# Two-layer graph network on one core: more tiles fetched row by row, through buffers of their own

## The chip, the cores and the metric

One core of a Trainium2 chip runs the whole program. The metric is the device time of one execution in microseconds. The profile is one more execution of the same program, recorded on the chip; its times are microseconds from its first instruction.

## What is computed

`x` has 12500 nodes with 256 features. 200000 edges go from `src` to `dst`, sorted by `dst`. Both layers sum the source rows of each node's edges, add the node's own row, and apply two dense products; at the end the input is added and each row is normalized.

```python
def gin_agg(h, src, dst, eps, n):
    return (1.0 + eps) * h + segment_sum(h[src], dst, n)

h = gin_agg(x, src, dst, eps1, n)          # [12500, 256]
h = relu(h @ W1a + b1a)                    # 512
h = relu(h @ W1b + b1b)                    # 512
h = gin_agg(h, src, dst, eps2, n)          # [12500, 512]
h = relu(h @ W2a + b2a)
out = layernorm(x + h @ W2b + b2b)         # [12500, 256]
```

All of it is in float32. In the kernel W2a is applied to the hidden rows before they are stored, so that layer 2 gathers and sums rows of `hidden` = relu(...) @ W2a.

## The kernel before

**Windows and rounds.** The edge list is cut into 112 windows of 14 tiles of 128 edges; four windows make a round, 28 rounds a layer. For a tile, POOL issues one indirect DMA (line 506) that gathers 128 rows of the table (`x` in layer 1, 1 KB a row; `hidden` in layer 2, 2 KB a row) into `rows`, a ring of 4 windows of slots in layer 1 and of 2 in layer 2. DVE builds a one-hot matrix per tile (line 906), and PE multiplies it with the gathered rows (line 618) into one PSUM bank per window. Two tiles of each window are split into a high and a low part by ACT (lines 753 and 756) and DVE (line 995) and multiplied by line 631; the next window uses the last of them again (line 604). DVE adds the nodes' own rows (`window_z`, line 954). Two windows are a half; per half PE transposes z (line 648) and makes the dense products (lines 659 and 684), ACT copies the transposes (`zT` at line 764, `hT` at line 767) and the products (lines 773 and 781), and in layer 2 DVE adds `resid` and takes the statistics (lines 968 to 982) and ACT scales (lines 786 and 790, `normalize`).

**The fetched tile.** In every round but a layer's first and last (26 of 28), one tile, number 11 of window 3, is not gathered by POOL. SP and ACT fetch its 128 rows with one plain DMA each:

```python
FETCH_J, FETCH_T = WINS - 1, TILES - 3
SP_CHUNKS = (20, 20, 20, 20)
ACT_CHUNKS = (8, 16, 8, 16)
```

`fetch_rows` (line 324) loads the byte addresses of a chunk's rows from `fetch_at` into registers (one load, line 321) and issues one DMA per row (line 331). There is one buffer `fetched`, one index row `fetch_idx` and one address row `fetch_at`. DVE makes `fetch_at` from `fetch_idx` at the start of a round (line 1026), when the tile of the round before has been used. PE waits for all 128 rows on 8 semaphores.

**Order of the work.** Each engine's program is one loop over the middle rounds with the first and last round written out. The order on SP, which issues all plain loads and stores, is by hand. In `round_steps` (line 451) it waits for windows 2 and 3 of the round before (line 380) and loads their indices, waits for `fetch_at_ready`, fetches 20 rows, waits for `z_done` of the round before, loads the own rows (`own_load`, lines 385 and 370), stores window 0 (lines 391 to 399), in layer 2 loads `resid`, fetches 20 rows, stores window 1, loads the indices of windows 0 and 1 of the next round behind two waits of line 380, fetches 20 rows, stores window 2, fetches 20 rows, stores window 3. ACT's order is in `half_steps` (line 797): after the split of a half's first window it fetches 8 rows (in layer 1 after the `hT` products), at the half's end 16 rows. POOL's is in `gather_window` (line 492): per window a wait for its indices, per group of tiles a wait for the ring's slots (lines 501 and 503), then one gather per tile.

`general` is a branch for graphs that don't fit the windows; it isn't taken here.

Of the kernel before, what the change touches and what calls it, by code (L numbers as in the profile page):

```python
# [68 lines left out]
SP_ROWS = sum(SP_CHUNKS)  # L69
EARLY = 4  # L70
# [19 lines left out]
def build(nc, x, src, dst, src_tiles, dst_tiles, w1a, b1a, w1b, b1b, w2a, b2a, w2b, b2b, eps1, eps2, out):  # L90
    ctx = ExitStack()
    with ctx:
# [100 lines left out]
        src_loaded = [sem(f"src_loaded{j}") for j in range(WINS)]  # L193
        dst_loaded = [sem(f"dst_loaded{j}") for j in range(WINS)]
# [3 lines left out]
        fetch_idx_in = sem("fetch_idx_in")  # L198
        fetch_at_ready = sem("fetch_at_ready")
        fetch_landed = [sem(f"fetch_landed{k}") for k in range(P // ROWS_SEM)]  # L200
# [90 lines left out]
        FIRST, STEADY, LAST = range(3)  # L291

        def gathered(kind, j, t):

            if kind == LAST and j == WINS - 1:
                return t < LAST_TILES
            return not (kind == STEADY and j == FETCH_J and t == FETCH_T)

        def gathers_in(layer, kind, slot, to=WINS):
            return sum(slot_of(layer, j, t) == slot and gathered(kind, j, t) for j in range(to) for t in range(TILES))  # L300

        def gathers_to(layer, r, kind, j, t):

            slot, r0 = slot_of(layer, j, t), layer * ROUNDS
            count = layer * (gathers_in(0, FIRST, slot) + (ROUNDS - 2) * gathers_in(0, STEADY, slot)
                             + gathers_in(0, LAST, slot)) + gathers_in(layer, kind, slot, j + 1)
            if kind != FIRST:
                count += gathers_in(layer, FIRST, slot) + (r - r0 - 1) * gathers_in(layer, STEADY, slot)
            return 16 * count

        def fetches_to(r, layer):
            return r - 2 * layer
# [11 lines left out]
        def fetch_rows(eng, kind, p0, n, layer):  # L324
# [3 lines left out]
            starts = load_regs(kind, fetch_at[0:1, p0:p0 + n], (N_NODES - 1) * row,  # L328
# [9 lines left out]
        def _(sp):  # L338
# [10 lines left out]
            for j in range(EARLY):  # L349
                load_src(j, j)  # L350
# [712 lines left out]
```

## Time and profile before

| | |
|---|---|
| median of 3 runs | 3933.92 us (3930.18 to 3940.58) |
| the profiled execution's own time | 3924.95 us |
| its span, first to last instruction | 3923.2 us |
| granted TensorE clock, mean | 0.986 of full |
| instructions | 60407 |
| HBM read and written | 681.49 MB and 44.04 MB |

How to read the rows further down: an engine's busy time counts its own instructions alone. Waiting, branching, register loads and issuing plain DMAs belong to its sequencer and are marked with a q (SPq, ACTq). On POOL an indirect DMA counts as busy, as POOL makes its descriptors itself. PE is the matmuls, PEld the weight loads beside them. In a list of waits, the name behind the arrow is what ended the wait; "issue" means that the engine waited for nothing that the profile shows. In a timeline, the square bracket holds the idle time before the instruction.

### The profile page before, as it was taken

To read this page: it belongs to the slowest core of one execution; us is meant where nothing else is said; L and a number is where in the kernel's file an instruction comes from. 1 tells how busy PE (TensorE), PEld (TensorE's weight loads), DVE (VectorE), ACT (ScalarE), POOL (GpSimd) and SP (SyncE) were. 2 spreads that over 40 slices of the span, in tenths; PEclk is the share of its full clock that TensorE was granted. 3 is DMA by queue.
4 is the path that set the end of the run, shared out by engine and by line. 5 is a ranking of instruction groups with operands and counts; after the bars stand their busy time and mean duration, and the time that the engine had idled before them with its cause. 6 is when DMAs were issued, how large, how long until landed. Compare 5 with 4: busy or idle time off the path is not lost.

```text
span 3923.2 us, 60407 instructions
## 1 busy us (share of the span) xinstructions
PE 3539.7 (90%) x12080; PEld 2133.7 (54%) x12080; DVE 1253.8 (32%) x4742; ACT 825.9 (21%) x1676; POOL 2930.8 (75%) x3083
## 2 busy tenths in 40 slices
PE   5998999899999988999889999999999999999998
PEld 4776667666666666766634444444444444444444
DVE  3222222222222222222223334343333434334343
ACT  1221222222222221222212122122121212122121
POOL 7777777777777777777567777777777777777776
PEclk9999999999999999999999999999999999999999
DMA  5444444444444444444368787787878778787886
GB/s 154 135 129 133 129 131 128 128 132 128 134 128 131 128 126 134 128 134 127 106 206 253 237 254 238 242 248 236 253 238 252 237 239 250 237 253 238 247 242 203
DMA packets 359815, 726.19 MB, mean 185 GB/s; under 512 B 131686, under 2 KB 178698, under 8 KB 359780
## 3 DMA queue, kind: packets, MB, share of 16 engines
q0 software_dynamic: 196736, 604.57, 52.0%
q1 hardware_dynamic: 154322, 114.25, 9.5%
q10 hardware_dynamic: 8722, 7.00, 0.6%
q14 instruction: 25, 0.20, 0.0%
q8 instruction: 10, 0.16, 0.0%
HBM read 681.49 MB, written 44.04 MB: 185 GB/s over the span
## 4 chain that ended last, share of the span: by engine, by line
POOL 65%; issue 21%; PE 9%; DMA 2%; POOLq 1%; ACTq 1%; DVE 0%; ACT 0%; SPq 0%; DVEq 0%
POOL rows L506 65%; PE a_ps L659 3%; PE sum_ps L618 3%; PE b_ps L684 2%; DMA rows<-hidden,src_idx 1%; DMA rows<-in_x,src_idx 1%; POOLq L503 1%; DMA before_cut<-in_dst 0%; PE sum_ps L631 0%; POOLq L504 0%; PE t_ps L648 0%; ACTq L331 0%; ACT zT L764 0%; ACTq L733 0%; POOLq L553 0%
## 5 line engine op out<-in xcount | busy, mean ns | idle before, releaser
L618 PE MATMUL sum_ps<-rows,onehot 128*128 128x256 f32 (+1 forms) x5260 | 1910.2, 500 | 192.8 <-DMA rows<-hidden,src_idx 95.1
L506 POOL DMA_INDIRECT rows<-hidden,src_idx x1537 | 1463.7, 952 | 500.9 <-issue 497.6
L506 POOL DMA_INDIRECT rows<-in_x,src_idx x1537 | 1465.7, 954 | 470.5 <-issue 463.0
L618 PEld LDWEIGHTS sum_ps<-rows,onehot 128*128 128x128 f32 x5260 | 940.5, 190 | 1043.4 <-DMA rows<-hidden,src_idx 520.2
L906 DVE TENSOR_SCALAR onehot<-iota,dst_rel 128x128 fp32r<-128x128 f32 x3375 | 697.2, 299 | 8.0
L954 DVE SCALAR_TENSOR_TENSOR z<-own,own_scale,sum_ps 128x256 f32<-128x256 f32 (+1 forms) x224 | 137.5, 614 | 1506.6 <-PE sum_ps L631 1493.0
L659 PE MATMUL a_ps<-aT,w1b_s 128*128 128x256 f32 x1792 | 396.0, 379 | 0.6 <-ACT aT L773 0.6
L684 PE MATMUL b_ps<-w2a_s,hT 128*128 128x512 f32 x896 | 393.8, 592 | 0.6 <-ACT hT L773 0.6
L659 PEld LDWEIGHTS a_ps<-aT,w1b_s 128*128 128x128 f32 x1792 | 340.4, 190 | 47.2 <-ACT aT L773 1.0
L684 PEld LDWEIGHTS b_ps<-w2a_s,hT 128*128 128x128 f32 x896 | 170.2, 190 | 191.3 <-issue 187.5
L659 PE MATMUL a_ps<-zT,w1a_s 128*128 128x256 f32 x896 | 228.8, 413 | 38.5 <-ACT zT L764 38.5
L995 DVE TENSOR_TENSOR low<-rows,a_ps 128x512 fp32r<-128x512 f32 x222 | 149.9, 686 | 272.8 <-ACT a_ps L756 272.8
L767 ACT ACTIVATE hT<-t_ps,b2a_s 128x256 f32<-128x256 f32 x224 | 94.2, 471 | 666.4 <-PE t_ps L648 666.4
L753 ACT ACTIVATE high<-rows 128x512 fp32r<-128x512 f32 x333 | 206.5, 620 | 80.2 <-DMA rows<-hidden,src_idx 80.2
L684 PE MATMUL b_ps<-w2b_s,hT 128*128 128x256 f32 x896 | 223.3, 392 | 0.0
L659 PEld LDWEIGHTS a_ps<-zT,w1a_s 128*128 128x128 f32 x896 | 175.3, 206 | 84.1 <-ACT zT L764 53.1
L631 PE MATMUL sum_ps<-high,onehot 128*128 128x256 f32 (+1 forms) x444 | 215.8, 496 | 0.0
L648 PE MATMUL t_ps<-ident,z 128*128 128x128 f32 x672 | 122.2, 298 | 100.3 <-DVE z L954 80.9
L995 DVE TENSOR_TENSOR low<-rows,t_ps 128x512 fp32r<-128x512 f32 x111 | 75.9, 684 | 391.6 <-ACT t_ps L756 391.5
L684 PEld LDWEIGHTS b_ps<-w2b_s,hT 128*128 128x128 f32 x896 | 161.0, 189 | 54.5 <-issue 37.2
L968 DVE TENSOR_TENSOR staged<-b_ps,resid 128x256 f32<-128x256 f32 x112 | 47.5, 424 | 419.7 <-DMA resid<-in_x 366.0
L773 ACT ACTIVATE hT<-a_ps,b1b_s 128x256 f32<-128x256 f32 x224 | 106.3, 474 | 333.8 <-PE a_ps L659 333.8
(72 smaller groups left out, 1477.3 us busy)
## 6 DMA issues: line engine op xcount, KB each, us to landing
fetched<-in_x SPq DMA_DIRECT2D x2080, 1.0 KB
fetched<-hidden SPq DMA_DIRECT2D x2080, 2.0 KB
hidden<-staged SPq DMA_DIRECT2D x112, 256.0 KB, 2.3
own<-hidden SPq DMA_DIRECT2D x112, 256.0 KB
rows<-in_x,src_idx POOLq DMA_INDIRECT x1537, 2.8
rows<-hidden,src_idx POOLq DMA_INDIRECT x1537, 4.0
fetched<-in_x ACTq DMA_DIRECT2D x1248, 1.0 KB
fetched<-hidden ACTq DMA_DIRECT2D x1248, 2.0 KB
```

The costliest lines, as they stand in the source:

```text
L506: pool.indirect_dma_start(out=rows_at(layer, j, t, t + 1), out_offset=None, in_=table[layer][0:N_NODES, :], in_offset=bass.IndirectOffsetO ...
L618: mm = nc.tensor.matmul(into, onehot[:, j % 2, 1 + t, :].bitcast(F32), tile, start=(t == 0 and not shared), stop=(cut_short and t == LAST_ ...
L631: mm = nc.tensor.matmul(into, onehot[:, j % 2, 1 + t, :], part(tile, layer, j, t, t + 1), start=False, stop=last)
L648: mm = nc.tensor.transpose(into[:, j * P:(j + 1) * P], z[:, j0 + j, k * P:(k + 1) * P], ident[:, :])
L659: mm = nc.tensor.matmul(a_ps[:, m % 2, 0:NODES_H], w[:, k, m * P:(m + 1) * P], inT[:, k, :], start=(k == 0), stop=(k == blocks - 1))
L684: mm = nc.tensor.matmul(into, hT[:, k, j * P:(j + 1) * P], w_last[layer][:, k, :], start=(k == 0 and layer == 0), stop=(k == MB - 1))
L753: nc.scalar.activation(part(high, layer, j, t0, t1).rearrange(form, t=t1 - t0), here, ACT.Copy).then_inc(high_done, 1)
L767: nc.scalar.activation(hT[:, k, :], t_ps[:, k % 2, 0:NODES_H], ACT.Relu, bias=b2a_s[:, k:k + 1]).then_inc(t_read, 1)
L773: nc.scalar.activation(to[:, m, :], a_ps[:, m % 2, 0:NODES_H], ACT.Relu, bias=bias[:, m:m + 1]).then_inc(a_read, 1)
L906: nc.vector.tensor_scalar(onehot[:, slot, t, :], iota[:, :], dst_rel[:, slot, t:t + 1], None, ALU.is_equal).then_inc(onehot_built, 1)
L954: nc.vector.scalar_tensor_tensor(out=z[:, j, 0:F], in0=own[:, j, 0:F], scalar=own_scale[:, layer:layer + 1], in1=sum_ps[:, j % 2, 0:F], op ...
L995: nc.vector.tensor_tensor(part(low, layer, j, t0, t1).rearrange(form, t=t1 - t0), rows_at(layer, j, t0, t1).rearrange(form, t=t1 - t0), hi ...
```

## The change

Three tiles per two rounds are fetched in layer 1 (window 2 of an odd round, windows 1 and 3 of an even one) and four in layer 2 (windows 1 and 3 of both), always tile 11. Each has its own buffer, index row, address row and semaphores (4 per buffer, 32 rows each). All loops run over pairs of rounds, 13 pairs in place of 26 rounds. SP fetches rows 0 to 75 of each tile in layer 1 and 0 to 59 in layer 2, in eight equal pieces per pair; a piece follows the order of STREAM, in which the tile (0, 1) is that of the next pair. ACT fetches the rest, 4, 8 and 27 rows per half in layer 1, 28 and 40 in layer 2. No register load covers more than 16 rows. The first pair's tile 0 is fetched by SP alone before the loop. The indices of a whole round come in two DMAs (src and dst) instead of eight, into two buffers by turns, issued one round ahead without waits of their own; those of rounds 0 and 1 are loaded at the start. DVE computes a tile's `fetch_at` right after the window that used its buffer.

```diff
-FETCH_J, FETCH_T = WINS - 1, TILES - 3
+PAIRS = (ROUNDS - 2) // 2
+FIRST, ODD, EVEN, LAST = range(4)
+PARITY = [0, 1, 0, 1]
+FETCHED = (((ODD, 2), (EVEN, 1), (EVEN, 3)), ((ODD, 1), (ODD, 3), (EVEN, 1), (EVEN, 3)))
+FETCH_T = TILES - 3
+BUFFERS = max(len(f) for f in FETCHED)
+STREAM = (((1, 0), (2, 0), (0, 1)), ((1, 0), (2, 0), (3, 0), (0, 1)))
-ROWS_SEM = 16
-SP_CHUNKS = (20, 20, 20, 20)
-ACT_CHUNKS = (8, 16, 8, 16)
-EARLY = 4
+ROWS_SEM = 32
+SP_ROWS = (76, 60)
+SP_STEPS = 8
+ACT_CHUNKS = ((4, 8, 27), (0, 28, 40))
+MOST_REGS = 16
...
-        fetched = sb("fetched", [P, F_HID])
-        fetch_idx = sb("fetch_idx", [1, P], I32)
-        fetch_at = sb("fetch_at", [1, P], I32)
+        fetched = sb("fetched", [P, BUFFERS, F_HID])
+        fetch_idx = sb("fetch_idx", [1, BUFFERS, P], I32)
+        fetch_at = sb("fetch_at", [1, BUFFERS, P], I32)
-        src_idx = sb("src_idx", [P, WINS, TILES], I32)
-        dst_idx = sb("dst_idx", [P, WINS, 1 + TILES], I32)
+        src_idx = sb("src_idx", [P, 2, WINS * TILES], I32)
+        dst_idx = sb("dst_idx", [P, 2, 1 + WINS * TILES], I32)
...
-            return not (kind == STEADY and j == FETCH_J and t == FETCH_T)
+            return not (t == FETCH_T and (kind, j) in FETCHED[layer])
...
+        def shares(layer, p0, n, lo, hi):
+
+            of = [(b, later, p) for b, later in STREAM[layer] for p in range(p0, p0 + n)][lo:hi]
+            for b, later in STREAM[layer]:
+                ps = [p for tile, _, p in of if tile == b]
+                for k in range(0, len(ps), MOST_REGS):
+                    yield b, later, ps[k], len(ps[k:k + MOST_REGS])
...
+                def fetch_first():
+
+                    sp.wait_ge(fetch_at_ready, starts_to(layer, 0, 0))
+                    sp.nop(nofuse=True)
+                    for p0 in range(0, P, MOST_REGS):
+                        fetch_rows(sp, mybir.EngineType.SP, 0, p0, MOST_REGS, layer)
+
+                def fetch_step(k, i, ends):
+
+                    n = len(FETCHED[layer]) * SP_ROWS[layer]
+                    for b, later, p0, rows_n in shares(layer, 0, SP_ROWS[layer], k * n // SP_STEPS, (k + 1) * n // SP_STEPS):
+                        if ends and later:
+                            continue
+                        if p0 == 0:
+                            sp.wait_ge(fetch_at_ready, starts_to(layer, i + later, b))
+                            sp.nop(nofuse=True)
+                            if not (ends or later):
+                                load_fetch_idx(b, i + 1, layer)
+                                if (b, later) == STREAM[layer][0]:
+                                    load_fetch_idx(0, i + 1, layer)
+                        fetch_rows(sp, mybir.EngineType.SP, b, p0, rows_n, layer)
+
+                def round_steps(rd, ends=False):
+
+                    r = rd.r
+                    steady = rd.kind in (ODD, EVEN)
+                    k = 0 if rd.kind == ODD else SP_STEPS // 2
+                    if steady:
+                        fetch_step(k, rd.pair, ends)
                     sp.wait_ge(z_done, r * WINS)
                     sp.nop(nofuse=True)
                     own_load(r, layer)
+                    if rd.kind != LAST:
+                        load_src(r + 1 - r0, 1 - PARITY[rd.kind])
+                        load_dst(r + 1 - r0, 1 - PARITY[rd.kind])
+                    elif layer == 0:
+                        load_src(0, 0)
+                        load_dst(0, 0)
                     store_windows(r - 1, (0,), layer)
                     if layer:
                         load_nodes(resid, F_OUT, x, (r - 1) * WINS, range(2, 2 + WINS), layer, resid_loaded)
+                    if steady:
+                        fetch_step(k + 1, rd.pair, ends)
                     store_windows(r - 1, (1,), layer)
+                    if steady:
+                        fetch_step(k + 2, rd.pair, ends)
                     store_windows(r - 1, (2,), layer)
+                    if steady:
+                        fetch_step(k + 3, rd.pair, ends)
                     store_windows(r - 1, (3,), layer)
...
-                pool.wait_ge(src_loaded[j], 16 * r + 16)
+                if j == 0:
+                    pool.wait_ge(src_loaded[PARITY[rd.kind]], idx_loads_to(layer, rd))
...
-                with pool.Fori(first + 1, last) as r:
+                with pool.Fori(0, PAIRS) as i:
+                    for rd in pair_rounds(layer, i):
+                        for j in range(WINS):
+                            gather_window(layer, j, rd)
...
                     if layer == 0:
                         relu_product(h, aT, b1a_s, 0)
-                        split_high(a, r, kind)
+                        split_high(a, rd)
+                        if steady:
+                            fetch_chunk(0, q, rd.pair, ends)
                         relu_product(h, hT, b1b_s, MB)
-                        if fetching:
-                            fetch_chunk(0 if j0 else 2)
+                        if steady:
+                            fetch_chunk(1, q, rd.pair, ends)
                         copy_products(h, j0, stores_before)
-                        split_high(b, r, kind)
+                        split_high(b, rd)
                     else:
-                        split_high(a, r, kind)
-                        if fetching:
-                            fetch_chunk(0 if j0 else 2)
+                        split_high(a, rd)
+                        if steady:
+                            fetch_chunk(1, q, rd.pair, ends)
                         normalize(h, j0)
-                        split_high(b, r, kind)
-                    if fetching:
-                        fetch_chunk(1 if j0 else 3)
+                        split_high(b, rd)
+                    if steady:
+                        fetch_chunk(2, q, rd.pair, ends)
...
+                def fetch_start(b, i):
+
+                    dve.wait_ge(fetch_idx_in[b], 16 * fetches_to(layer, i, b))
+                    nc.vector.tensor_scalar(fetch_at[:, b, :], fetch_idx[:, b, :], float(F * 4), None, ALU.mult
+                                            ).then_inc(fetch_at_ready, 1)
...
+                        sums(rd, j, result=result)
+                        if (rd.kind, j) in FETCHED[layer] and not ends:
+                            fetch_start(FETCHED[layer].index((rd.kind, j)), rd.pair + 1)
```

## Rows read from the trace of the kernel before

**Rows 1.** The page: busy time of each engine; one of the two instruction queues.
```profile
PE 3539.7 (90%) x12080; PEld 2133.7 (54%) x12080; DVE 1253.8 (32%) x4742; ACT 825.9 (21%) x1676; POOL 2930.8 (75%) x3083
...
q14 instruction: 25, 0.20, 0.0%
```

**Rows 2.** The page, part 4: the chain that ended last, by engine and by line.
```profile
POOL 65%; issue 21%; PE 9%; DMA 2%; POOLq 1%; ACTq 1%; DVE 0%; ACT 0%; SPq 0%; DVEq 0%
```

**Rows 3.** Groups of POOL, layer 1 and layer 2: shapes, count | busy, mean ns | idle before.
```profile
L506 POOL DMA_INDIRECT rows<-in_x,src_idx x1537 | 1465.7, 954 | 470.5 <-issue 463.0 <-PE sum_ps L618 4.9 <-DMA src_idx<-in_src_tiles 2.4
...
L506 POOL DMA_INDIRECT rows<-hidden,src_idx x1537 | 1463.7, 952 | 500.9 <-issue 497.6 <-PE sum_ps L631 3.1 <-PE sum_ps L618 0.3
```

**Rows 4.** Timeline of POOL: layer 2's first gather, the last gather: start, us, idle before.
```profile
1970.99 0.94 POOL L506 DMA_INDIRECT rows<-hidden,src_idx  x1 [32.60 <-issue]
...
3902.03 0.95 POOL L506 DMA_INDIRECT rows<-hidden,src_idx  x1 [0.30 <-issue]
```

**Rows 5.** Windows of the steady parts: length, busy by engine, clock, DMA share, GB/s.
```profile
600.00:1600.00 1000.00, 913.54 (x3698) 673.32 (x3698) 257.56 (x1055) 219.95 (x434) 757.75 (x795) 0.97 0.45 130
2200.00:3600.00 1400.00, 1287.71 (x3557) 599.73 (x3555) 538.75 (x1920) 289.23 (x607) 1060.52 (x1114) 1.00 0.80 244
```

**Rows 6.** Waits, 600 to 1600 and 2200 to 3600: us in total, times, longest.
```profile
PE sum_ps L618 <- DMA rows<-in_x,src_idx: 47.8, 89, 0.8
...
DVE staged L968 <- DMA resid<-in_x: 290.4, 21, 15.4
...
PE sum_ps L618 <- DMA rows<-hidden,src_idx: 58.1, 131, 1.3
```

**Rows 7.** Timeline of SP at the start of a round of layer 2.
```profile
2532.82 6.46 SPq L331 DMA_DIRECT2D fetched<-hidden  x20
...
2544.74 2.36 SPq L370 DMA_DIRECT2D resid<-in_x  x4
```

**Rows 8.** Line 321 on ACT: one load for 8 rows; then 2200 to 3600 (ns min/median/max).
```profile
L321 ACTq TENSOR_LOAD <-fetch_at x1: 723/723/723, 2499.1 to 2499.1; - x1
...
L321 ACTq TENSOR_LOAD <-fetch_at x81: 712/1188/1550, 2212.0 to 3594.9; - x81
```

**Rows 9.** Waits of SP's queue, the whole run and 2200 to 3600.
```profile
SPq L380 <- PE sum_ps L631: 1262.8, 168, 26.8
...
SPq L380 <- PE sum_ps L631: 398.9, 41, 13.8
```

**Rows 10.** Timeline of ACT in layer 2, a round.
```profile
2499.90 0.51 ACTq L331 DMA_DIRECT2D fetched<-hidden  x1
...
2509.06 0.20 ACT L786 ACTIVATE std<-var_eps 128x2 f32<-128x2 f32 x1 [7.93 <-DVE var_eps L977]
...
2515.69 5.37 ACTq L331 DMA_DIRECT2D fetched<-hidden  x16
2531.64 0.84 ACT L767 ACTIVATE hT<-t_ps,b2a_s 128x256 f32<-128x256 f32 x2 [16.21 <-PE t_ps L648]
...
2557.61 0.20 ACT L786 ACTIVATE std<-var_eps 128x2 f32<-128x2 f32 x1 [22.07 <-DVE var_eps L977]
```

**Rows 11.** Timeline of ACT early in layer 1.
```profile
92.80 0.60 ACT L764 ACTIVATE zT<-t_ps 128x512 f32<-128x512 f32 x1 [7.72 <-PE t_ps L648]
...
116.68 5.34 ACTq L331 DMA_DIRECT2D fetched<-in_x  x16
123.98 0.60 ACT L764 ACTIVATE zT<-t_ps 128x512 f32<-128x512 f32 x1 [7.71 <-PE t_ps L648]
```

**Rows 12.** DMA view: ACT's queue, 2200:3600; gathers in 2521.2:2531, 2567.4:2573.9, 2540.2:2550 (us to landing).
```profile
q10 hardware_dynamic: 1933, 1.98, 0.5%
...
rows<-hidden,src_idx POOLq DMA_INDIRECT x8, 3.7
...
rows<-hidden,src_idx POOLq DMA_INDIRECT x6, 4.1
...
rows<-hidden,src_idx POOLq DMA_INDIRECT x8, 6.6
```

More of the change, by code:

```diff
@@ L27 @@
 from concourse import mybir
+from collections import namedtuple
 from contextlib import ExitStack
@@ L311, in fetches_to, with gathers_to @@
-        def fetches_to(r, layer):
-            return r - 2 * layer
+            return sum(slot_of(layer, j, t) == slot and gathered(layer, kind, j, t) for j in range(to) for t in range(TILES))
+        def gathers_to(layer, rd, j, t):
+            slot = slot_of(layer, j, t)
+            in_pair = [gathers_in(n, ODD, slot) + gathers_in(n, EVEN, slot) for n in range(2)]
+            count = layer * (gathers_in(0, FIRST, slot) + PAIRS * in_pair[0] + gathers_in(0, LAST, slot))
+            count += gathers_in(layer, rd.kind, slot, j + 1)
+            if rd.kind != FIRST:
+                count += gathers_in(layer, FIRST, slot) + rd.pair * in_pair[layer]
+            if rd.kind == EVEN:
+                count += gathers_in(layer, ODD, slot)
+            return 16 * count
@@ L823, in _, with round_halves @@
+                    if steady:
+                        fetch_chunk(2, q, rd.pair, ends)
+                def round_halves(rd, ends=False):
+                    half_steps(2 * rd.r - 1, 2, rd, rd.r - 1, ends)
+                    half_steps(2 * rd.r, 0, rd, rd.r, ends)
+                first, last = first_round(layer), last_round(layer)
                 for j in range(HALF):
-                    split_high(j, first, FIRST)
+                    split_high(j, first)
                 if layer == 0:
@@ L834, in _ @@
+                with act.Fori(0, PAIRS - 1) as i:
+                    for rd in pair_rounds(layer, i):
+                        round_halves(rd)
+                for rd in pair_rounds(layer, PAIRS - 1):
+                    round_halves(rd, ends=True)
+                round_halves(last)
+                h = 2 * last.r + 1
                 copy_transposes(h)
@@ new lines, in _ @@
+                first, last = first_round(layer), last_round(layer)
+                for b in range(len(FETCHED[layer])):
+                    fetch_start(b, 0)
+                for j in range(WINS):
+                    sums(first, j, reused=(layer == 1),
+                         result=(2 * first.r, 0, first.r, resid_batches(first.r)) if j == HALF else None)
+                with dve.Fori(0, PAIRS - 1) as i:
+                    for rd in pair_rounds(layer, i):
+                        round_sums(rd, ends=False)
@@ L1030, in _ @@
+                for rd in pair_rounds(layer, PAIRS - 1):
+                    round_sums(rd)
+                round_sums(last)
                 if layer:
-                    result_half(2 * last + 1, 2, last, 16 * N_WIN)
+                    result_half(2 * last.r + 1, 2, last.r, 16 * N_WIN)
 _INS = ['x', 'src', 'dst', 'src_tiles', 'dst_tiles', 'L0_gnn_W1a', 'L0_gnn_b1a', 'L0_gnn_W1b', 'L0_gnn_b1b', 'L0_gnn_W2a',
```

276 lines of the change are left out of this document (135 added, 141 removed).

## The prediction

> **What bounds the kernel now.** I read the page first. POOL is busy 2930.8 of 3923.2 us and PE 3539.7 [rows 1], so by busy share PE looks like the bound. The chain that ended last says otherwise: POOL's gathers (L506) hold 65% of it, and another 21% is "issue" [rows 2]. The POOL groups of the two layers explain that share: 1537 gathers per layer, each busy 954 or 952 ns, and an idle before each that almost nothing ends but "issue" (463.0 of 470.5 us, 497.6 of 500.9) [rows 3]. One gather therefore costs POOL (1465.7 + 470.5 − 2.4) / 1537 = 1.258 us in layer 1 (2.4 is the first wait for indices). In layer 2, (1463.7 + 500.9 − 32.6) / 1537 = 1.257 us, where 32.6 is the pause between the layers [rows 3, 4]. Neither value contains a wait for anybody. A round has 55 gathers, so 69.2 and 69.1 us. The windows of the steady parts agree: 795 gathers in 1000 us, 1114 in 1400 [rows 5]. PE is busy 91% and 92% there, so it has some 6.0 us and 5.5 us a round to spare; its waits name the gathered rows, 47.8 us in 14.5 rounds of layer 1 and 58.1 us in 20.3 rounds of layer 2 [rows 5, 6]. PE follows the gathers; it doesn't drive them.
>
> **The change, part by part.**
>
> *Gathers removed.* Before, one tile per middle round is fetched row by row, 26 per layer. After, layer 1 fetches 39 and layer 2 fetches 52. POOL loses 13 gathers in layer 1 and 26 in layer 2: 13 × 1.258 + 26 × 1.257 = 16.4 + 32.7 = **49.0 us**, on the chain, if POOL stays the pace. Rounds become 68.5 us and 67.9 us on average. The pause of 32.6 us between layers and the 21.2 us behind the last gather at 3902.03 [rows 4] have no fetch in them and stay.
>
> *SP.* It now issues 1.5 × 76 = 114 and 2 × 60 = 120 rows a round instead of 80. Twenty rows take 6.46 us [rows 7], 0.323 each. A register load for 16 rows takes ACT 1.19 us and one for 8 takes 0.72 [rows 8]; I take that for SP as well, and by the same slope 1.4 for its old 20-row loads and 0.96 for 12. Layer 2 adds 40 × 0.323 = 12.9 us and 8 × 1.15 − 4 × 1.4 = 3.6 us of loads, and loses six index issues of about 0.4 us: +14 us a round. Before, SP waited 398.9 us in 20.3 rounds at its index waits (L380) [rows 9], 19.7 us a round, so 5.7 us stay, or 4.5 against the shorter round. Layer 1 adds about 13 against 1262.8 / 56 = 22.5 us a round over the whole run [rows 9]. Cost nothing; if that cover were gone, the own rows would come late and DVE's z with them. Stores, fetch waits and own_load queue behind each other there, but a tile's buffer is free again one window after it is used, some 30 us or more before its next rows must be complete.
>
> *Order on SP.* The first fetch piece of a round stood between fetch_at and own_load: fetch from 2532.82, own behind it, resid from 2544.74 [rows 7], and DVE waited up to 15.4 us for resid (290.4 us over the stretch) [rows 6]. Now that piece belongs to a tile whose buffer was freed long ago, so it can be issued before the round's z_done. Own and resid go out some 8 us earlier. ACT's Sqrt at 2557.61 comes 22 us after the split [rows 10] because of that resid; it should now follow its own fetch rows instead. This gives no time by itself, as POOL is the pace, but it makes room on ACT.
>
> *ACT, layer 2.* It issues 136 rows a round instead of 48, in pieces of 28 and 40 per half. This is the tight place. Sixteen rows take 5.37 us, 0.336 each [rows 10]. The 28 cost 9.4 + 1.19 + 0.96 = 11.6 us; before, the first of its rows went at 2499.90, behind a 0.72 load [rows 8, 10], so they would run from 2499.1 to 2510.7, some 1.6 us behind the Sqrt's old time in that half (2509.06 [rows 10]). The 40 cost 13.4 + 1.19 + 1.19 + 0.72 = 16.5 us. Their load stands where that of 2515.69 stood, at 2514.5, which a landing gathered tile releases; they end at 2531.0. The next hT copy was at 2531.64 and with one gather less it is due at about 2531.2 (a half is 33.9 us). So 0.2 us are left. A lateness up to the 2 us that PE can spare per half is absorbed by PE's idle time, and POOL may run almost two windows ahead of PE, so I cost it at nothing. Its bounds: nothing at the low end; at the high end each of five loads at the longest 1.55 us [rows 8], 1.8 us a half, 52 halves, less what PE spares, so about 25 us.
>
> *ACT, layer 1.* 27 rows close a half instead of 16: 9.1 + 1.19 + 0.9 = 11.2 us from about 115.4 to 126.6, where the zT copy stood at 123.98 in the early phase [rows 11]. While PE is still behind from its late start it will therefore catch up slowly, 34.0 us a half instead of 31.2, against POOL's 34.3. It has most of the layer for it: so nothing, at most 10 us at the layer's end. The four rows that now go out ahead of the hT copies take some 2 us and fit the idle there, which is as long.
>
> *The rest.* Index loads once per round take POOL's three waits and SP's six issues away; POOL's idle before a gather is the same with or without a wait ahead, so 0 (bounds 0 and −5 us). DVE gets one or two fetch_at products a round, 0.2 us each beside long idle; PE waits on 4 semaphores instead of 8 for a fetched tile; both 0. Preloading the first dst indices starts PE some 5 us earlier; POOL does not wait for PE then, so 0. The initial 128 rows on SP (about 52 us per layer) end before their tile is due in round 1: 0.
>
> **Sum.** The profiled execution took 3924.95 us; 3924.95 − 49.0 = 3875.9. It is 9.0 us below the median 3933.92, so the median after should be **3885**.
>
> [...]
>
> **The rivals.**
> (a) *ACT takes the pace in layer 2.* It has 0.2 us to spare in a half. Anything more, a slow load or a pause at the loop's end, makes every hT late and costs PE's spare time first. ACT's loop body grows: each row is a register move and a DMA, 272 rows a pass of two rounds now against 48 a round. In the stretch 2200 to 3600 the DMA view has no instruction queue at all, while the whole run shows 25 such packets on the larger of its two [rows 1], so today's loops run without loading code. If each of 12 passes had to load code once or twice at the nearest price, a landing of 3.7 to 6.6 us [rows 12], of which ACT can win back about 3 us a pass, layer 2 loses some 20 us: 3905. Against it: pauses come once per pass, and PE's spare is 11 us a pass. The Trainium skill, Runtime: NRT & Kernel Launch, Instruction fetch mechanics, says that a taken branch whose target is outside the small window of instructions held (32 KiB for most engines) must fetch it first; by that rule ACT and SP, with some 600 instructions a pass, would pause in every pass, and no row of the kernel before shows such a loop on them.
> (b) *One DMA engine becomes the bound; the case on the other side.* Each fetched row is a single data packet: ACT's queue moved its some 970 rows with 1933 packets, data and semaphore, in 0.5% of 16 engines over 1400 us, 0.115 us a row [rows 12]. If all rows go through one engine, that engine carries its share of the rest, 0.80 × 69.1 − 0.9 = 54.4 us a round [rows 5], plus 14.7 us before: 69.1 of 69.1. After, 53.5 + 29.4 = 83 us a round, 14 more than before, 26 times: 3885 + 33 + 364 = about 4280. From 67.9 us of real load it costs, from 69.7 the kernel is slower than before. Against it: an engine that full would delay each gather's landing, and gathers land in 3.7 us with no row in flight, 4.1 us with both queues issuing, but 6.6 us when own and resid move [rows 12]. The packet times overlap, then. [...]
> (c) *SP takes the pace in layer 2.* By the sum above its work is 67.9 − 4.5 = 63.4 us a round, in a fixed order behind z_done and the stores. If the new pieces cost it 5.7 us more a round than I sum (each tile's first piece waits for fetch_at, each piece stands ahead of own or of a store), own rows come late, z and PE with them, and a round stays at 69 us. Layer 1, with 10 us to spare, keeps its 16 us: 3918. For: SP is the second tightest queue. Against: own_load now stands ahead of three of the four pieces, not behind one, and POOL may run on while PE waits.
>
> **How the numbers follow.** What a measurement can tell here is about 0.3%, 11.8 us. The forecast (3885, own range 3874 to 3896 from runs that spread 10 us and a POOL cost known to 0.3%) gets 0.70; (a) with 3896 to 3912 gets 0.13; (c) 0.07; (b) 0.06 with any price; 0.04 is for a larger gain. Range 3872 to 3912, which leaves out (b), (c) and little of (a). Faster by over 0.3%: 0.70 + 0.13 + 0.04 and a third of (c), 0.89. Within 0.3%: the rest of (c), 0.05. Slower: (b), 0.06.
>
> **What would show it.** POOL: 1524 and 1511 gathers, still 1.257 us each with "issue" before them, rounds of 68.5 and 67.9 us. PE busy 92 to 94% in the steady parts. DVE's wait for resid gone. SP's waits small but there. ACT's hT idle in layer 2 near zero, and the rows of its large piece ending just at the copy. Wrong if POOL shows idle ended by PE or ACT, if gathers land later than 5 us on median, or if instruction packets appear in the middle of a layer with gaps on ACT beside them.

## The result and the profile after

The changed kernel takes **4280.24 us** (median of 4 runs, 4253.98 to 4282.82), the kernel before 3936.99 (4 runs beside it): 1.0859 times as long, 95% interval 1.0813 to 1.0905. The forecast was 3885, a gain of 49 us; it is a loss of 343. The profiled execution took 4281.67 us, its span is 4279.9. The page of the kernel after, its busy line, the instruction queue, the chain by engine and by line, and POOL's two groups:

```profile
PE 3563.2 (83%) x12080; PEld 2298.4 (54%) x12080; DVE 1253.5 (29%) x4765; ACT 823.8 (19%) x1676; POOL 2901.2 (68%) x3044
...
q14 instruction: 365, 2.99, 0.2%
...
SPq 36%; PE 34%; issue 13%; ACTq 13%; ACT 1%; DMA 1%; POOL 1%; DVE 1%; POOLq 0%; DVEq 0%
SPq L366 18%; PE a_ps L718 17%; SPq L356 13%; PE b_ps L743 9%; ACTq L366 9%; PE sum_ps L677 7%; ACTq L356 3%; SPq L409 2%; SPq L428 1%; POOL rows L563 1%; ACT zT L824 1%; ACT t_ps L816 0%; SPq L434 0%; PE sum_ps L662 0%; SPq L381 0%
...
L563 POOL DMA_INDIRECT rows<-hidden,src_idx x1511 | 1442.0, 954 | 687.2 <-issue 490.7
L563 POOL DMA_INDIRECT rows<-in_x,src_idx x1524 | 1457.9, 957 | 657.7 <-issue 426.8
```

POOL has the 1511 and 1524 gathers that the prediction counted, and one gather is as busy as before, 954 and 957 ns against 952 and 954 [rows 3]. But it idles 687.2 and 657.7 us where it idled 500.9 and 470.5, and the chain no longer runs through it: 65% POOL has become 36% SP's queue and 34% PE [rows 2]. On SP it lies in the row DMAs (L366) and in L356, the register loads ahead of them, with 13% of the span. Instruction packets went from 25 to 365 [rows 1]. The steady parts, in the columns of rows 5:

```profile
600.00:1600.00 1000.00, 837.44 (x3286) 643.39 (x3285) 224.90 (x936) 196.48 (x388) 667.13 (x699) 0.89 0.40 116
2200.00:3600.00 1400.00, 1178.24 (x3285) 608.86 (x3284) 497.37 (x1780) 266.51 (x560) 980.96 (x1029) 0.92 0.75 228
```

In layer 1 POOL now makes a gather every 1.431 us (699 in 1000 us, where there were 795), in layer 2 one every 1.361 us (1029 in 1400 us, where there were 1114). With 54.5 and 54 gathers a round that is 78.0 and 73.5 us, against the 68.5 and 67.9 forecast: 26 × 9.5 + 26 × 5.6 = 393 us, all but 2 us of the distance from 3885 to 4280. (This sum by windows is rough: POOL runs ahead of PE at the start of layer 1, 159 gathers from 100 to 300 us, and part of that layer's loss shows as a pause between the layers of 70.8 us instead of 32.6.) So both layers lose. The waits, first 600 to 1600 (PE and POOL), then 2200 to 3600 (DVE, PE and POOL), then those of SP's queue in the two stretches (us in total, times, longest):

```profile
PE a_ps L718 <- ACT zT L824: 148.2, 25, 10.6
...
POOL rows L563 <- PE sum_ps L690: 87.8, 25, 3.9
...
DVE staged L1042 <- DMA resid<-in_x: 193.4, 18, 14.2
...
PE t_ps L707 <- ACT hT L827: 178.7, 37, 10.1
...
POOL rows L563 <- PE sum_ps L677: 79.6, 57, 3.8
...
SPq L509 <- DVE z L1028: 91.1, 13, 11.1
...
SPq L509 <- DVE z L1028: 2.6, 1, 2.6
```

Part of POOL's idle time is now ended by PE, 87.8 us in layer 1 and 79.6 in layer 2, which is the first sign by which the prediction was to be called wrong. The two layers are held by different queues. In layer 2 SP waits 2.6 us in 1400: it has no slack at all, where it had 398.9 us of index waits [rows 9]. In layer 1 it still has 91.1 us, 7 a round, while PE waits up to 10.6 us for ACT's zT copy. More of SP's time than forecast goes into the register loads of line 356 (ns min/median/max): one of 13 rows, one of 16 rows some 7 us later, and all of both stretches:

```profile
L356 SPq TENSOR_LOAD <-fetch_at x1: 1248/1248/1248, 1033.8 to 1033.8; - x1
...
L356 SPq TENSOR_LOAD <-fetch_at x1: 3581/3581/3581, 1040.7 to 1040.7; - x1
...
L356 SPq TENSOR_LOAD <-fetch_at x114: 921/2718/3882, 604.3 to 1591.1; - x114
...
L356 SPq TENSOR_LOAD <-fetch_at x151: 1120/1529/3697, 2202.0 to 3590.1; - x151
```

The load at 1033.8 covers rows 44 to 56 of a tile, the one at 1040.7 rows 57 to 72. Three rows more cost 2.3 us more. Sorted by their first row, the 16-row loads of SP fall into two heaps in layer 1: those that start at row 0 or 28 take 1.1 to 1.7 us, those that start at 9, 19, 38, 47 or 57 take 3.6 to 3.9. In layer 2, with loads of 16 and 14 rows, the ones at 0 and 16 take 1.0 to 1.6 us and those at 30 and 46 3.1 to 3.7. A register holds a 4-byte address, so the short loads are those whose first address lies at a multiple of 16 bytes. Every load of the kernel before starts at such a row (0, 20, 40, 60 on SP, 80, 88, 104, 112 on ACT). That gave theory A. The second suspect is ACT's closing piece. Its timeline in one half of layer 1 (start, us, idle before; three of the four aT copies shown):

```profile
1031.70 0.60 ACT L824 ACTIVATE zT<-t_ps 128x512 f32<-128x512 f32 x1 [17.43 <-issue]
1034.46 0.47 ACT L833 ACTIVATE aT<-a_ps,b1a_s 128x256 f32<-128x256 f32 x1 [2.16 <-PE a_ps L718]
1036.17 0.47 ACT L833 ACTIVATE aT<-a_ps,b1a_s 128x256 f32<-128x256 f32 x1 [1.23 <-PE a_ps L718]
1037.88 0.47 ACT L833 ACTIVATE aT<-a_ps,b1a_s 128x256 f32<-128x256 f32 x1 [1.23 <-PE a_ps L718]
...
1056.39 0.60 ACT L841 ACTIVATE staged<-b_ps 128x512 f32<-128x512 f32 x1 [2.84 <-PE b_ps L743]
...
1058.03 10.66 ACTq L366 DMA_DIRECT2D fetched<-in_x  x27
1068.80 0.60 ACT L824 ACTIVATE zT<-t_ps 128x512 f32<-128x512 f32 x1 [10.80 <-issue]
```

The 27 rows end at 1068.7 and the next zT copy follows at 1068.80. The zT copy before it was at 1031.70: 37.1 us for a half that was to take 34.0 (39.0 on average over the stretch). The copies of aT are 1.71 us apart where the kernel before has them 0.86 apart in its quick halves and up to 1.6 in others. PE alone, in three stretches of that half (length, busy, granted clock, DMA share, GB/s):

```profile
1022.00:1031.70 9.70, 0.00 (x0) 0.63 0.68 195
1031.80:1034.40 2.60, 2.05 (x5) 0.50 0.41 113
1042.00:1056.00 14.00, 14.00 (x51) 1.00 0.33 92
```

Here PE stood idle for 9.7 us, waiting for zT, and when its products began the granted clock was 0.50, the 1.2 GHz level; in 1042 to 1056 it was 1.00, the 2.4 GHz level. A late zT thus costs twice, once as waiting and once in the products behind it, which ACT in its turn waits for. (The kernel before has this too in some halves, with less of it: from zT at 1015.19 to the second staged copy at 1038.75 it takes 23.6 us, in the next half 21.9, here 24.7.)

### The profile page after: what moved, and what is told of

Read it like the earlier page. It is cut to its first block, busy times and chain, and to the rows that moved or that the text cites. A ratio compares the mean times of both kernels' runs of the same rounds, so it can differ in the third digit from the quotient of the medians.

```text
span 4279.9 us, 69492 instructions
## 1 busy us (share of the span) xinstructions
PE 3563.2 (83%) x12080; PEld 2298.4 (54%) x12080; DVE 1253.5 (29%) x4765; ACT 823.8 (19%) x1676; POOL 2901.2 (68%) x3044
## 4 chain that ended last, share of the span: by engine, by line
SPq 36%; PE 34%; issue 13%; ACTq 13%; ACT 1%; DMA 1%; POOL 1%; DVE 1%; POOLq 0%; DVEq 0%
SPq L366 18%; PE a_ps L718 17%; SPq L356 13%; PE b_ps L743 9%; ACTq L366 9%; PE sum_ps L677 7%; ACTq L356 3%; SPq L409 2%; SPq L428 1%; POOL rows L563 1%; ACT zT L824 1%; ACT t_ps L816 0%; SPq L434 0%; PE sum_ps L662 0%; SPq L381 0%
## 5 line engine op out<-in xcount | busy, mean ns | idle before, releaser
L563 POOL DMA_INDIRECT rows<-hidden,src_idx x1511 | 1442.0, 954 | 687.2 <-issue 490.7
L563 POOL DMA_INDIRECT rows<-in_x,src_idx x1524 | 1457.9, 957 | 657.7 <-issue 426.8
L677 PE MATMUL sum_ps<-rows,onehot 128*128 128x256 f32 (+1 forms) x5182 | 1794.3, 497 | 26.1 <-DMA rows<-hidden,src_idx 20.2
L677 PEld LDWEIGHTS sum_ps<-rows,onehot 128*128 128x128 f32 x5182 | 1001.5, 195 | 707.7 <-issue 592.3
L718 PE MATMUL a_ps<-zT,w1a_s 128*128 128x256 f32 x896 | 332.9, 552 | 300.7 <-ACT zT L824 300.7
L718 PEld LDWEIGHTS a_ps<-zT,w1a_s 128*128 128x128 f32 x896 | 253.4, 291 | 371.0 <-ACT zT L824 314.0
L707 PEld LDWEIGHTS t_ps<-ident,z 128*128 128x128 f32 x672 | 78.5, 155 | 398.1 <-ACT hT L827 275.9
```

The source lines that it names most:

```text
L563: pool.indirect_dma_start(out=rows_at(layer, j, t, t + 1), out_offset=None, in_=table[layer][0:N_NODES, :], in_offset=bass.IndirectOffsetO ...
L677: mm = nc.tensor.matmul(into, onehot[:, j % 2, 1 + t, :].bitcast(F32), tile, start=(t == 0 and not shared), stop=(cut_short and t == LAST_ ...
L707: mm = nc.tensor.transpose(into[:, j * P:(j + 1) * P], z[:, j0 + j, k * P:(k + 1) * P], ident[:, :])
L718: mm = nc.tensor.matmul(a_ps[:, m % 2, 0:NODES_H], w[:, k, m * P:(m + 1) * P], inT[:, k, :], start=(k == 0), stop=(k == blocks - 1))
```

## The experiments

All take the layers' windows 600:1600 and 2200:3600 as their yardstick. Each ratio is against runs of the kernel before on the same chip, whose median was 3936.99 us beside the result and 3921.05 to 3925.58 beside the experiments. A difference between times of two sets can therefore be off by up to 16 us; the ratios are not. **Theory A**: register loads that start off a multiple of 4 rows are slow and fill SP and ACT. **Theory B**: it is the number of rows, code loading (the longer loops fetching their instructions anew), or the clock.

**The cuts moved.**
```diff
+            lo, hi = ((v + 2) // 4 * 4 for v in (lo, hi))
             of = [(b, later, p) for b, later in STREAM[layer] for p in range(p0, p0 + n)][lo:hi]
```


> The changed kernel with its cuts moved by at most two rows, so that every register load of row addresses starts at a row divisible by 4; nothing else is changed. Theory A (loads that start elsewhere are the cost): SP's loads of 16 rows fall from 3.6 to about 1.2 us, which takes some 10 us a round off SP in layer 1 and 7.7 us in layer 2; rounds fall from 78.0 to 70 us or less and from 73.5 to 70 us or less, 26 of each: about 3960 to 4010 us. Theory B (the number of rows, code loading in the longer loops or the lower clock is the cost): the loads may get shorter, but the time stays above 4200 us.

4032.86 us, ratio 1.0283 (1.0265 to 1.0300): 247 us less than the changed kernel, with one line; in ratios the loss goes from 8.6% to 2.8%. The windows, SP's loads and its wait for z in layer 1, and its wait for z in layer 2:

```profile
600.00:1600.00 1000.00, 869.52 (x3484) 669.83 (x3483) 242.76 (x1008) 205.66 (x406) 712.26 (x748) 0.92 0.42 124
2200.00:3600.00 1400.00, 1263.12 (x3551) 656.21 (x3550) 540.90 (x1941) 287.78 (x607) 1048.57 (x1103) 0.95 0.79 246
```

```profile
L357 SPq TENSOR_LOAD <-fetch_at x124: 532/1024/1622, 609.9 to 1594.1; - x124
...
SPq L510 <- DVE z L1029: 180.7, 14, 18.1
...
SPq L510 <- DVE z L1029: 70.7, 18, 7.2
```

The median load fell from 2.7 to 1.0 us. Layer 2 is at 1.269 us a gather, 68.5 us a round, nearly POOL's pace, and SP waits there again, 70.7 us or 3.5 a round. Layer 1 is at 1.337, 72.9 us a round, so the time stays above theory A's range. SP waits 180.7 us there, 13 a round, so SP isn't the pace. PE keeps waiting for zT (114.4 us in 28 halves).

**On SP alone.** The same line under `if p0 == 0:`.

> The same shift on SP's cuts alone; ACT keeps its cuts as in the changed kernel (27 of its 39-row pieces in layer 1 start off a multiple of 4, none of layer 2 does). Theory A with SP as the pace: nearly all of the gain of the full shift, within 30 us of it. Theory A with ACT's closing piece in layer 1 as a second pace: the gain in layer 2 is the whole one, that in layer 1 is at most half, so some 60 to 120 us above the full shift. Theory B: no change, above 4200 us.

4148.03 us, 1.0571 (1.0553 to 1.0589), 115 us above the full shift, as the second branch has it:

```profile
600.00:1600.00 1000.00, 835.21 (x3299) 642.32 (x3298) 228.56 (x948) 195.93 (x387) 665.48 (x698) 0.90 0.39 116
2200.00:3600.00 1400.00, 1242.25 (x3489) 637.57 (x3488) 526.95 (x1891) 280.75 (x592) 1040.87 (x1091) 0.94 0.78 242
```

Layer 1 has 698 gathers, as with no shift at all (699); layer 2 has 1091 instead of 1029. So SP's slow loads cost time in layer 2 and, as long as ACT is the pace, none in layer 1. There ACT's own slow loads cost: its loads take 6.8 us a half in the changed kernel and 3.5 with all cuts moved.

**The kernel before with slow loads.**
```diff
-SP_CHUNKS = (20, 20, 20, 20)
-ACT_CHUNKS = (8, 16, 8, 16)
+SP_CHUNKS = (19, 19, 21, 21)
+ACT_CHUNKS = (9, 16, 8, 15)
```


> The kernel before with the same number of rows and loads, but cuts of 19, 19, 21, 21 rows on SP and 9, 16, 8, 15 on ACT, so that three of four loads on each queue start off a multiple of 4. Theory A: those loads take 3.5 to 4.2 us on SP instead of 1.2 to 1.4, and 2 to 3.6 us on ACT instead of 0.7 to 1.2; SP has 22 us a round to spare in layer 1 and 5.7 in layer 2, so the time rises by 0 to 60 us. Theory B: the loads stay at 0.7 to 1.4 us and the time at 3925 to 3945 us.

3948.13 us, 1.0063 (1.0046 to 1.0080). The loads of SP and ACT in layer 2, and SP's index wait:

```profile
L321 SPq TENSOR_LOAD <-fetch_at x81: 1612/3916/4686, 2210.6 to 3596.8; - x81
...
L321 ACTq TENSOR_LOAD <-fetch_at x81: 952/1962/4065, 2212.7 to 3599.0; - x81
...
SPq L380 <- PE sum_ps L631: 225.2, 41, 6.8
```

The lengths change by one row at most, and SP's median goes from 1.23 to 3.92 us. ACT's four show that the start decides: 9 rows from row 80 take 0.96 us, but 8 rows from 105 1.92; 15 rows from 113 take 3.40, 16 rows from 89 3.87 (medians), where 16 from a multiple of 4 took 1.20. SP's index wait falls from 398.9 [rows 9] to 225.2 us, 8.6 us a round, and the kernel loses only 27 us: where there is slack, the slow loads eat slack.

**Code loading alone.** The kernel before with SP's loop written out three rounds a pass and ACT's four; SP's part of the edit:
```diff
...
-                with sp.Fori(r0 + 1, r0 + ROUNDS - 2) as r:
-                    round_steps(r, next_fetch=True)
+                with sp.Fori(0, (ROUNDS - 3) // 3) as i:
+                    for k in range(3):
+                        round_steps(i * 3 + r0 + 1 + k, next_fetch=True)
+                round_steps(r0 + ROUNDS - 3, next_fetch=True)
...
```


> The kernel before with SP's loop written out three rounds a pass and ACT's four, some 780 and 700 instructions between two branches instead of 262 and 174 (the changed kernel has 655 and 691); the work in a round is the same. Theory A (code loading is real but small): instruction packets all through the layers and a pause of 3 to 4 us after the branch on each of the two queues, 8 and 6 times a layer, yet a time within 0.5% of the kernel before. Rival (code loading sets the pace): more than 1% slower, over 3970 us.

3920.74 us, 1.0003 (0.9993 to 1.0012), no difference. The instruction queue, and the window of layer 2:

```profile
q14 instruction: 236, 1.93, 0.2%
...
2200.00:3600.00 1400.00, 1284.82 (x3557) 602.65 (x3556) 541.45 (x1929) 289.17 (x607) 1060.32 (x1115) 1.00 0.80 245
```

The code is loaded, 236 packets instead of 25, and the first instruction behind the branch comes 3.4 us (SP) and 2.8 us (ACT, medians) after it instead of 0.2; POOL doesn't notice. The same was done to the kernel of 3912.71 us below, which has the long loops and less slack: four passes of SP's and of ACT's loop written out as one.

> The same kernel as the one with closing pieces of 19 rows, four passes of SP's and of ACT's loop written out as one, so three branches a layer on each instead of twelve; the work is the same and all code is still loaded. If the pauses of 3.0 and 3.4 us behind these branches cost time now that layer 2 has no slack on either queue: up to 9 times 3 us in layer 2, 3885 to 3905 us. If they hide: 3908 to 3918 us. If loading code in a straight run costs more than the pauses: slower than 3918 us.

3915.76 us, 0.9984 (0.9969 to 0.9999), against 0.9971 (0.9959 to 0.9982) of the same kernel not written out. The intervals overlap, and a gain from fewer branches is excluded beyond a few microseconds: the pauses hide there too. So longer loops cause no loss by themselves in a kernel at or near POOL's pace. In the changed kernel, whose queues have no slack, the pauses (3.6 us on SP and 3.2 on ACT, medians, 12 in each layer) were not tested apart. There they may be a share of the loss, by my estimate at most 12 × 3.2 us on ACT in layer 1 and 12 × 3.6 us on SP in layer 2, some 80 us together; the kernels below keep the long loops and lose nothing once the queues have slack.

**ACT's closing piece in layer 1.** Three ways to make it shorter, all with the cuts moved: two tiles instead of three; the same rows placed otherwise; nine rows of a half given to SP.
The first, with 80 rows on SP and pieces of 0, 8 and 16 on ACT:
```diff
-FETCHED = (((ODD, 2), (EVEN, 1), (EVEN, 3)), ((ODD, 1), (ODD, 3), (EVEN, 1), (EVEN, 3)))
+FETCHED = (((ODD, 3), (EVEN, 3)), ((ODD, 1), (ODD, 3), (EVEN, 1), (EVEN, 3)))
...
-STREAM = (((1, 0), (2, 0), (0, 1)), ((1, 0), (2, 0), (3, 0), (0, 1)))
+STREAM = (((1, 0), (0, 1)), ((1, 0), (2, 0), (3, 0), (0, 1)))
...
-SP_ROWS = (76, 60)
+SP_ROWS = (80, 60)
...
-ACT_CHUNKS = ((4, 8, 27), (0, 28, 40))
+ACT_CHUNKS = ((0, 8, 16), (0, 28, 40))
```


> The aligned kernel (4033 us) with layer 1 fetching two tiles in two rounds, 80 rows on SP and 48 on ACT each, as in the kernel before; layer 2 keeps its four tiles and both keep the long loops. Theory A2 (what is left of the loss is ACT's 27-row piece in layer 1, which stands ahead of the zT copies): layer 1 falls from 72.9 to 69.1 us a round or so, layer 2 stays at 68.5, about 3905 to 3925 us, a little faster than before. Rival (what is left is code loading or the clock in the long loops): layer 1 keeps 71 us or more a round and the time stays above 3970 us.

The second:
```diff
-ACT_CHUNKS = ((4, 8, 27), (0, 28, 40))
+ACT_CHUNKS = ((4, 16, 19), (0, 28, 40))
```


> The aligned kernel with the same rows, but ACT's pieces in layer 1 are 4, 16 and 19 rows of a half instead of 4, 8 and 27: eight rows leave the piece ahead of the zT copies for the place ahead of the staged copies, where ACT waits 3.8 us for PE. Theory A2: a half of layer 1 falls from 36.4 us by 2 to 3 us to POOL's 34.3, the time to 3920 to 3950 us. Rival (ACT's whole work or the long loops set the pace, not the place of the piece): within 20 us of 4033 us.

The third:
```diff
-SP_ROWS = (76, 60)
+SP_ROWS = (88, 60)
-ACT_CHUNKS = ((4, 8, 27), (0, 28, 40))
+ACT_CHUNKS = ((4, 12, 14), (0, 28, 40))
```

> The aligned kernel with 88 rows of each layer 1 tile on SP instead of 76, and pieces of 4, 12 and 14 rows on ACT. SP gets 18 rows a round more, about 7 us of the 13 us that it waits for z in a round; ACT gets 9 rows less in a half. Theory A2: layer 1 goes at POOL's 34.3 us a half, 3915 to 3940 us. Rival (SP becomes the pace in its place): own rows late, z_done's wait on SP gone, above 3980 us.

3921.96 us (1.0002, 0.9993 to 1.0012), **3912.71** (0.9971, 0.9959 to 0.9982) and 3911.00 (0.9969, 0.9956 to 0.9981). Theory A2, that ACT's 27-row piece is what is left of the loss, holds in all three; the last two came 4 to 7 us below their ranges. For the second, the windows and one half of ACT in layer 1:

```profile
600.00:1600.00 1000.00, 918.26 (x3733) 690.31 (x3733) 260.18 (x1067) 222.64 (x440) 757.33 (x796) 0.96 0.45 132
2200.00:3600.00 1400.00, 1264.89 (x3558) 658.85 (x3557) 541.74 (x1940) 285.66 (x605) 1041.46 (x1096) 0.94 0.80 245
...
1006.72 0.60 ACT L825 ACTIVATE zT<-t_ps 128x512 f32<-128x512 f32 x1 [9.96 <-PE t_ps L708]
...
1021.28 5.58 ACTq L367 DMA_DIRECT2D fetched<-in_x  x16
1027.06 0.60 ACT L842 ACTIVATE staged<-b_ps 128x512 f32<-128x512 f32 x1 [6.58 <-issue]
1028.59 0.60 ACT L842 ACTIVATE staged<-b_ps 128x512 f32<-128x512 f32 x1 [0.94 <-PE b_ps L744]
...
1042.09 0.60 ACT L825 ACTIVATE zT<-t_ps 128x512 f32<-128x512 f32 x1 [11.89 <-PE t_ps L708]
```

Layer 1 is at 796 gathers, POOL's pace, though ACT issues no row less than in the run with 748. In 22 of 29 halves the zT copy now waits for PE's transposes. The sixteen rows stand where ACT waited for PE's product anyway; the first product is ready when they end, so the staged copies come 1.5 us apart instead of 3.4. From zT to the second staged copy it is 21.9 us, as in the kernel before at full clock (92.80 to 114.66); with the 27-row piece the same stretch took 24.7 (1031.70 to 1056.39). In the third the rows cost SP: its wait for z in layer 1 vanishes and DVE waits up to 21.2 us for own rows, yet POOL keeps its pace.

**Layer 2.** The second and third kernel above have 1096 and 1092 gathers there, the first 1105. Four kernels, each from the second above. Rows moved ahead of the Sqrt (the last of the four has 44 and 24):
```diff
-ACT_CHUNKS = ((4, 16, 19), (0, 28, 40))
+ACT_CHUNKS = ((4, 16, 19), (0, 36, 32))
```


> The kernel with closing pieces of 19 rows (3913 us) and, in layer 2, pieces of 36 and 32 rows on ACT instead of 28 and 40: eight rows leave the piece ahead of the hT copies for the one ahead of the Sqrt. In the profile of that kernel layer 1 goes at POOL's pace (796 gathers in 1000 us) and layer 2 doesn't (1096 in 1400 us, 1.277 us each instead of 1.257). Theory A3 (ACT's 40-row piece is what is late in layer 2): 0.5 to 1 us a round less, 3885 to 3902 us. Rival (SP or the pauses at the loops' ends hold layer 2): 3908 to 3918 us. Rival 2 (the Sqrt piece is just as tight, so that the staged rows come late): slower than 3918 us.

Rows given to SP:
```diff
-SP_ROWS = (76, 60)
+SP_ROWS = (76, 64)
-ACT_CHUNKS = ((4, 16, 19), (0, 28, 40))
+ACT_CHUNKS = ((4, 16, 19), (0, 28, 36))
```


> The same kernel with 64 rows of each layer 2 tile on SP instead of 60, and pieces of 28 and 36 on ACT: four rows a half less on ACT, eight rows a round more on SP, some 2.6 us of the 3.7 us a round that SP waits for z there. Theory A3: 3890 to 3908 us. Rival (SP is as tight as ACT in layer 2, as its fixed order puts own rows behind the fetches): 3913 us or slower, with DVE's wait for own or resid grown.

Three tiles, as layer 1 has them:
```diff
-FETCHED = (((ODD, 2), (EVEN, 1), (EVEN, 3)), ((ODD, 1), (ODD, 3), (EVEN, 1), (EVEN, 3)))
+FETCHED = (((ODD, 2), (EVEN, 1), (EVEN, 3)), ((ODD, 2), (EVEN, 1), (EVEN, 3)))
...
-STREAM = (((1, 0), (2, 0), (0, 1)), ((1, 0), (2, 0), (3, 0), (0, 1)))
+STREAM = (((1, 0), (2, 0), (0, 1)), ((1, 0), (2, 0), (0, 1)))
...
-SP_ROWS = (76, 60)
+SP_ROWS = (76, 76)
...
-ACT_CHUNKS = ((4, 16, 19), (0, 28, 40))
+ACT_CHUNKS = ((4, 16, 19), (0, 16, 23))
```


> The same kernel with three tiles in two rounds in layer 2 too, 76 rows on SP and 52 on ACT each, in pieces of 16 and 23 rows of a half. ACT issues 78 rows a round in layer 2 instead of 136, SP 114 instead of 120, POOL 54.5 gathers instead of 54. If the fourth tile is carried by queues that are too full, this one goes at POOL's pace of 1.257 us a gather, 68.5 us a round: 3890 to 3902 us, faster than with four tiles. If the fourth tile pays (its queues are not the limit), it is 0 to 16 us slower than with four: 3913 to 3929 us.

> The aligned kernel with 4, 16 and 19 rows on ACT in layer 1 and 44 and 24 instead of 36 and 32 in layer 2 (3883 us with those, 3913 us with 28 and 40). Layer 2 went at POOL's pace with 36 and 32 (1116 gathers in 1400 us), so there is nothing left to gain: 3878 to 3892 us if the piece ahead of the Sqrt has room for eight rows more; above 3895 us if it doesn't, with DVE's wait for the standard deviation grown and the split behind it late.

With 36 and 32 rows: **3882.84 us**, 0.9896 (0.9876 to 0.9915), 2 us below its expected range. Its windows:

```profile
600.00:1600.00 1000.00, 920.24 (x3748) 692.91 (x3747) 264.78 (x1083) 223.14 (x442) 757.05 (x797) 0.96 0.45 132
2200.00:3600.00 1400.00, 1276.08 (x3618) 663.90 (x3617) 555.44 (x1970) 290.71 (x615) 1059.92 (x1116) 0.95 0.80 248
```

Both layers are at POOL's pace. Four rows a half given to SP instead: 3910.43 (0.9972, 0.9961 to 0.9984), no gain, between the two answers expected; SP's wait in layer 2 falls from 67.0 to 6.3 us and DVE's for resid doubles to 162.7. Three tiles in layer 2: 3888.05 (0.9910, 0.9894 to 0.9927), 2 us below its range, better than four on full queues, no better than four placed well. With 44 and 24 rows: **3872.87**, 0.9871 (0.9854 to 0.9887), 5 us below its range. That is 10 us less than with 36 and 32, but on another chip and with intervals that overlap, so this last gain isn't shown. Its POOL groups:

```profile
L564 POOL DMA_INDIRECT rows<-hidden,src_idx x1511 | 1439.0, 952 | 489.4 <-issue 468.9
L564 POOL DMA_INDIRECT rows<-in_x,src_idx x1524 | 1452.6, 953 | 467.9 <-issue 456.9
```

Busy and idle of the two groups sum to 3848.9 us here and to 3900.8 before [rows 3]: 51.9 us less, where the prediction had 49.0. As this kernel and the one with 36 and 32 have all the row DMAs and the long loops, the number of rows is out as a cause of the loss.

**Pieces without the shift.** The changed kernel with `ACT_CHUNKS = ((4, 16, 19), (0, 36, 32))` alone.

> The changed kernel (4280 us) with the pieces of the fastest version on ACT, 4, 16 and 19 rows in layer 1 and 36 and 32 in layer 2, and its cuts left as they fall, so that loads again start off a multiple of 4. Theory A with the pieces second: SP's loads alone hold the rounds at 74 to 78 us in layer 1 and about 73 us in layer 2, whatever ACT does: 4080 to 4250 us, at most half of the loss of the changed kernel is gone. Rival (the place of the pieces was the cause all along, and the shift of the cuts worked by making ACT's pieces shorter): below 4000 us.

4118.38 us, 1.0491 (1.0473 to 1.0508), 162 us less than the changed kernel. The larger part of the loss is still there:

```profile
600.00:1600.00 1000.00, 883.88 (x3570) 679.97 (x3569) 252.22 (x1029) 208.66 (x416) 732.25 (x769) 0.93 0.43 127
2200.00:3600.00 1400.00, 1179.48 (x3276) 613.75 (x3274) 501.53 (x1796) 264.62 (x559) 971.28 (x1020) 0.91 0.74 227
```

Layer 1 improves from 699 to 769 gathers. SP now never waits there, while PE still waits 100.0 us for zT, so either queue may hold it; layer 2 stays (1020, 1029). The four corners are 4280 (neither), 4033 (shift), 4118 (pieces), 3883 (both): the shift is worth 247 or 235 us, the pieces 162 or 150 (in ratios 5.8 or 6.0 points and 3.7 or 3.9). The two causes are nearly additive, and with both removed nothing of the loss is left.

## Why the prediction was wrong

The step that failed is the cost of register loads in *SP*, and the same figures carried into *ACT, layer 1*. I took 1.19 us for 16 rows from loads of the kernel before [rows 8], 1.15 on average over the new loads, and applied it to every load. The row held for what it showed, loads that start at a multiple of 4; the change cut its stream of 228 and 240 rows into eighths, and of eight pieces six start elsewhere in layer 1 and four in layer 2. Their loads of 14 to 16 rows cost 3.1 to 3.9 us. In the traces SP's loads take 20.6 us a round in layer 1 and 18.1 in layer 2, with the cuts moved 9.8 and 9.3: 10.8 and 8.8 us a round, and in layer 2 I had found 4.5 spare. The rest of that sum was nearly right: with the cuts moved SP works 68.5 − 3.5 = 65.0 us a round in layer 2, where I had 63.4. The pause behind the branch, 3.5 us in two rounds, for which the sum had no term, would explain the difference. With 8.8 more that is 73.8, and the round took 73.5. I named the point at which rival (c) decides, 5.7 us a round more than summed, and the layer went past it; but I gave it 0.07 and let it end at 3918, as if a queue that is past its limit cost only the gain.

The second step is *ACT, layer 1*: 34.0 us a half against POOL's 34.3 (its own terms give 31.2 + 126.6 − 123.98 = 33.8), costed at nothing to 10 us. With aligned loads it took 36.4, 2.1 more than POOL, and moving eight rows took 120 us off, 52 halves × 2.3. The sum of ACT's own work was about right. What it lacked is what a late zT does: PE waits, its granted clock is at the lower level when it starts, and zT to the second staged copy grows from 21.9 to 24.7 us. A margin of 0.3 us in a loop of two engines that wait for each other is none.

*ACT, layer 2* said that 0.2 us are left, that lateness is absorbed, and gave 25 us as the upper bound, which doesn't follow from its terms: 1.8 us a half is less than the 2 us that it lets PE spare. The placement cost 30 us (3913 to 3883), not nothing and above that bound.

*Gathers removed* held: 49.0 us predicted, 51.9 in the POOL rows of the version at POOL's pace, which came 52.7 us under the kernel before (3925.58); 3.8 of the 51.9 are a shorter pause between the layers, 28.8 us instead of 32.6. *Order on SP* held in part: the own rows go out 1.6 us behind the last z before them with the cuts moved (median in layer 2), 9.6 in the kernel before, so 8 us earlier as forecast. But DVE still waits for resid, 193.4 us in layer 2 against 290.4 [rows 6], 78.7 to 174.4 with the cuts moved. *The rest* held as far as the runs show.

Rival (a) named ACT and code loading. ACT did take the pace, in layer 1, by its closing piece; the code is loaded as it said, and costs nothing measurable where it was tested. By the rule of the Trainium skill that I cited there (Runtime: NRT & Kernel Launch, Instruction fetch mechanics) a branch out of the instructions held must fetch them first; the traces agree, with 2.8 to 3.6 us behind such branches. Rival (b) gave 4280, and that number is a coincidence: full DMA engines didn't set the pace. The DMA share fell from 0.45 to 0.40 and from 0.80 to 0.75, and the version with all the row DMAs and no slow load runs at POOL's pace with 0.80.

Left open: why a load from another row is slower, which no run takes apart; and whether 44 and 24 rows are better than 36 and 32. Their profiles end 20.5 and 31 us behind the start of POOL's last gather, with POOL's times equal, so if the 10 us are real they lie at the end of the kernel; what is shorter there wasn't tried.

## What to carry to other kernels

Give a price from a row only to operations of the same form as in that row, start address included; a cut of a stream at k·n/8 makes forms that the old kernel never had. Round such cuts to 16 bytes. And where an engine or a queue is left with tenths of a microsecond, place its DMA issues in a wait that it has anyway, before thinking about how many there are: with the same 39 rows a half, moving eight of them from ahead of the copy that PE waits for to ahead of one that waits for PE gave 120 us.

## What the runs showed of the hardware

**Register loads and their start.** On both queues a load of 16 addresses takes about 1.2 us from a 16-byte boundary (on SP up to 1.7) and 3.3 to 4.3 off it. From a boundary 4 addresses take 0.5 us and each further four some 0.2; off it each address costs some 0.2 (8 in 1.92 us, 16 in 3.87). Addresses left over behind the last full four are dear on a boundary too: 3 rows from row 16 take 0.93 us, 19 rows from row 0 1.6, where 20 take 1.2 to 1.4. The Trainium skill (Runtime: NRT & Kernel Launch, Instruction fetch mechanics) gives about 200 ns a register, in bulk too, for register loads, which that page describes as loads from HBM. The loads here read SBUF: those off a boundary come out near that figure (3.58 us for 16, 224 ns each), the aligned ones don't (1.2 us for 16, 75 ns each), and for these the measurement decides.

**Loop bodies.** On SP and ACT, loops of 655 to 776 instructions pause 2.8 to 3.6 us (medians) behind their branch; those of 262 and 174 instructions go on after 0.2 us, and DVE's of 309 after 0.3.

**The clock.** The granted clock in the window of layer 1 is 0.89 with 699 gathers and PE waiting 148.2 us for zT, 0.92 with 748 and 114.4 us, 0.96 with 796 and 35.6 us.
